# Moving the residual addition of each expert tile from VectorE to GpSimd

### What does this kernel compute?

```python
topk_ids = jnp.argmax(x @ gate_w, axis=-1)
order = jnp.argsort(topk_ids)
sorted_x = (x * scores)[order]
g = ragged_dot(sorted_x, routed_gate_w, tokens_per_expert)
u = ragged_dot(sorted_x, routed_up_w, tokens_per_expert)
d = ragged_dot(silu(g) * u, routed_down_w, tokens_per_expert)
routed_out = d[inv]
...
x = x + gb * (shared_out + routed_out)
```

### What was edited?

VectorE's `m_residual` is gone; `scatter_tile` on GpSimd waits for the gated product, adds the residual with the same operands, and scatters after its own addition has signalled `m_y_sb`.

```diff
             def scatter_tile(t, r):
+                pool.wait_ge(m_y_mul, t.at(1, 1))
+                alone(pool)
+                pl.tensor_tensor(m_y[r % RY], m_y[r % RY], mx[r][:, ROW_Z:ROW_Z + D], ALU.add).then_inc(m_y_sb, 1)
                 pool.wait_ge(m_id_ready, t.at(1, 1))
                 alone(pool)
                 pool.wait_ge(m_y_sb, t.at(1, 1))
...
-            def m_residual(t, r):
-
-                dve.wait_ge(m_y_mul, t.at(1, 1))
-                v.tensor_tensor(m_y[r % RY], m_y[r % RY], mx[r][:, ROW_Z:ROW_Z + D], ALU.add).then_inc(m_y_sb, 1)
-
             def tile(t, r, first=False):
 
                 old = None if first and r < 4 else (t.plus(-4), (r - 4) % R)
                 if not (first and r < 1):
                     m_activate(t.plus(-1), (r - 1) % R, old)
-                if old is not None:
-                    m_residual(*old)
...
             m_activate(*last(1), last(4))
-            m_residual(*last(4))
-            m_gated(*last(3))
-            m_residual(*last(3))
-            for n in (2, 1):
+            for n in (3, 2, 1):
                 m_gated(*last(n))
-                m_residual(*last(n))
```

### Where does the old version spend its time?

The page is one execution under the profiler, slowest core; times in us unless marked ns, Lnnn a source line. Parts: engine busy times, 40 slices in busy tenths (PEclk is TensorE's granted clock), DMA queues, the critical chain, the costliest instruction groups (busy, mean ns, idle before and its releaser), DMA issues.

```text
span 908.2 us, 18704 instructions
## 1 busy us (share of the span) xinstructions
PE 841.7 (93%) x5753; PEld 387.0 (43%) x5754; DVE 630.8 (69%) x2207; ACT 682.6 (75%) x1124; POOL 223.3 (25%) x297
## 2 busy tenths in 40 slices
PE   4599999999999999999999999999999857999994
PEld 2223434343434443434443434434343344666662
DVE  7555959686867777686859595968673464666763
ACT  1398988888898988897979798888889603666652
POOL 2000121212213030303121212121211222565653
PEclk8599999999999999999999999999999967999998
DMA  3996010101001010101010101010100244555551
GB/s 101 327 303 196 2 53 2 54 11 45 30 25 48 9 54 1 54 1 54 1 54 1 54 1 54 1 54 1 48 20 31 92 149 132 155 156 150 158 143 39
DMA packets 42113, 65.05 MB, mean 72 GB/s; under 512 B 5038, under 2 KB 31815, under 8 KB 42000
## 3 DMA queue, kind: packets, MB, share of 16 engines
q1 hardware_dynamic: 35168, 46.32, 18.1%
q0 software_dynamic: 6656, 16.93, 5.2%
q10 hardware_dynamic: 176, 0.40, 0.1%
HBM read 40.11 MB, written 24.56 MB: 71 GB/s over the span
## 4 chain that ended last, share of the span: by engine, by line
PE 76%; DVE 14%; issue 4%; ACT 2%; DMA 1%; SPq 1%; POOL 0%; DVEq 0%; POOLq 0%; ACTq 0%
PE pv L1266 21%; PE sc L1255 13%; PE sc L1443 7%; PE ps_a L1200 5%; DVE stack L764 4%; PE ps_c L1339 3%; PE pv L1274 3%; PE ps_a L1216 3%; PE ps_a L1330 2%; PE ps_a L1331 2%; PE ps_c L1459 2%; PE ps_c L1300 2%; PE ps_a L1459 2%; PE pv L1450 2%; DVE ffn_t L890 2%
## 5 line engine op out<-in xcount | busy, mean ns | idle before, releaser
L546 ACT ACTIVATE arena<-sc 128x1024 f32<-128x1024 f32 x512 | 511.4, 1036 | 95.9 <-PE sc L1255 95.9
L1266 PE MATMUL pv<-arena,vx 128*16 128x512 f32 x2048 | 270.8, 601 | 0.3 <-ACT arena L546 0.2
L1255 PE MATMUL sc<-arena 32*128 32x512 f16 x1024 | 182.5, 387 | 5.4 <-ACT arena L546 3.6
L1255 PEld LDWEIGHTS sc<-arena 32*128 32x128 f16 x1024 | 45.4, 91 | 219.4 <-issue 127.1
L517 POOL DMA_INDIRECT out<-o_tok,m_id x80 | 78.7, 984 | 69.5 <-issue 40.1
L1443 PE MATMUL sc<-wgu,qk_sq 128*128 x160 | 84.2, 609 | 0.3 <-DVE qk L1120 0.3
L489 POOL DMA_INDIRECT expert_rows<-rows,place_i x64 | 64.0, 1000 | 76.5 <-DVE rows L902 51.3
L628 ACT ACTIVATE qk<-sc 128x256 f32<-128x256 f32 x80 | 30.7, 384 | 50.4 <-PE sc L1443 50.4
L1114 DVE SCALAR_TENSOR_TENSOR qk<-qk,sc 128x256 f32<-128x256 f32 x80 | 33.7, 421 | 49.5 <-ACT qk L628 49.4
L718 DVE TENSOR_TENSOR qk<-ps_a,wn_all 128x256 f32<-128x256 f32 x61 | 25.8, 422 | 60.1 <-ACT qk_sq L551 60.1
L473 POOL TENSOR_SCALAR score<-score 128x4 f32<-128x4 f32 x16 | 5.2, 324 | 221.1 <-ACT score L575 221.1
(11 more groups left out here) (239 smaller groups left out, 1374.7 us busy)
## 6 DMA issues: line engine op xcount, KB each, us to landing
stack<-expert_rows SPq DMA_DIRECT2D x51, 194.0 KB
expert_rows<-tmp_c SPq DMA_DIRECT2D x2, 3104.0 KB, 24.8
mod_c<-mod_rows SPq DMA_DIRECT2D x16, 256.0 KB
wgu<-in_L_ffn_routed_gate_w SPq DMA_DIRECT2D x1, 4096.0 KB, 24.2
wgu<-in_L_ffn_routed_up_w SPq DMA_DIRECT2D x1, 4096.0 KB, 35.4
hT<-expert_rows SPq DMA_DIRECT2D x10, 194.0 KB
h_a<-expert_rows SPq DMA_DIRECT2D x10, 194.0 KB
vx<-expert_rows SPq DMA_DIRECT2D x10, 194.0 KB
```

Source lines behind the costliest of these rows:

```text
L546: nc.scalar.activation(probs[s % NP], sc[s % 2][:, :], ACT.Exp, scale=c_reg).then_inc(exp_done, 1)
L1255: last = te.matmul(sc[s % 2][:, n * N:(n + 1) * N], qks[p][q, 1, g, t * 128:(t + 1) * 128], qks[p][q, 0, g, :], start=True, stop=True)
L1266: last = te.matmul(pv[g % 2][32 * j:32 * j + 16, :], vx[p][:, t, g * HG + j, :], probs[(2 * u + j // 2) % NP][:, j % 2 * N:(j % 2 + 1) * N ...
```

### How fast was the old version?

| | before |
|---|---|
| median of 3 runs | 908.1 us (907.49 to 908.64) |
| profiled execution | 910.04 us, span 908.2 us |
| busy of the span: PE / DVE / ACT / POOL | 841.7 (93%) / 630.8 (69%) / 682.6 (75%) / 223.3 us (25%) |
| busy from 768 to 840 us (72 us): PE / DVE / ACT / POOL | 71.77 / 50.17 / 45.47 / 42.46 us |
| scatters of the expert stage | 80, the first begins at 766.70, the last at 899.17 us |

### Did it help?

Slower: a run takes 6.0% more time than it did.

| | before | after |
|---|---|---|
| median | 907.8 us (906.29 to 908.64, 4 runs) | 961.58 us (960.35 to 963.69, 4 runs) |
| profiled execution, its span | 910.04 us, 908.2 us | 960.35 us, 958.5 us |
| first scatter to last scatter | 766.70 to 899.17: 132.5 us | 763.39 to 949.47: 186.1 us |
| last scatter to the end of the span | 9.0 us | 9.0 us |

The ratio of after to before is 1.0601 (95% interval 1.0581 to 1.0622): 54 us slower. The two spans differ by 50.3 us only, because the attention stage of the profiled run before ended some 3 us later than after. Between the first and the last scatter the expert stage took 53.6 us more, which is the whole loss.

The account below looks back on a forecast made before the run. It took GpSimd, at 2.17 us per tile over TensorE's 1.64 us, to bound the expert stage: 79 periods add 39 us, the tail about 1 us, so 908 + 40 = 948 us, range 920 to 970.

Parts of the forecast that it names:

- Exposed preparation: On GpSimd, the scatter's own preparation, about 0.7 us, would no longer overlap the scatter before; entered as 0.75 us per tile.
- The sum: GpSimd's expert-stage period: 0.98 + 0.1 + 0.34 + 0.75 = 2.17 us; 79 periods make 171.4 us, 39 us more.
- The strongest way to the other side: Preparation still overlaps; GpSimd needs 1.62 us per tile, time stays 908 us; chance within 0.2% 0.07, faster 0.04.
- Size of the add: GpSimd's residual add per tile: a quarter of 1.08 us is 0.27, with some fixed part 0.34 us.
- the step from scatter to add: On GpSimd, the time between a scatter and the next add, estimated at 0.1 us per tile.
- The extra 1 us for the tail: At the end of the expert stage, the last tile would add about 1 us.
- the four result buffers: In the expert stage, they would pass GpSimd's delay (2.17 us against 1.64 us) back to VectorE and TensorE.
- What VectorE gained: VectorE's residual add, 0.28 us, stands off TensorE's path, so removing it frees time that nothing waits for.

### Why was the prediction right in direction and too low in size?

**The main cause.** After the change the kernel took 961.58 us in place of 907.8 us, because GpSimd sets the pace of the expert stage with 2.33 us per tile, where TensorE had set it with 1.64 us. Of this period 0.84 us is a gap between the add and the scatter, because the scatter waits for a sum that GpSimd has only just signalled. Before the change 71 of the 80 scatters also began 0.83 to 0.87 us after their sum, but VectorE formed that sum while GpSimd was busy with the scatter before, and scatter and idle time together still fitted into TensorE's 1.64 us. Now scatter, add and gap stand in a row on one engine. With the adds made one tile ahead, so that each scatter waits for an older sum, the gap was 0.17 us and the kernel took 913.15 us in place of 961.58 us; before the change it took 907.37 us in the same series. With VectorE still adding and an add of the same size on GpSimd whose result nothing uses, it took 908.09 us.

**Exposed preparation.** The prediction read from the trace before that a scatter begins 0.85 us after VectorE's add, an ordinary GpSimd instruction only 0.17 us after its releaser, and a queued scatter 0.30 us after the one before it. It concluded that the scatter has some 0.7 us of preparation which hides when the scatter's waits are met early, and that the new order would bare it. That held: 0.84 us measured. The sum entered 0.75 us, less than the 0.85 us read from the rows, without saying why; the rows as read would have given the gap. The strongest way to the other side, that the preparation would still overlap, did not come about; it did as soon as the add ran one tile ahead. What the chip does in the 0.67 us (0.84 - 0.17) no row tells; shown is only that they go when the sum is older, and that a sum of VectorE that comes late bares them as well: 0.84 us in the run with the unused add.

**Size of the add.** Forecast 0.34 us, measured 0.47 us. This is the largest mis-sized term: 79 x 0.13 = 10 us. The estimate took a quarter of a 128x512 GpSimd multiplication (1.08 us) and a small fixed part. With only one column added the instruction took 0.21 us, so the fixed part is large, and the other 127 columns cost 2.1 ns each ((0.47 - 0.21) / 127). The trace before had only hints of it: GpSimd's 128x4 additions of a constant took 0.24 us, but its 128x4 powers (each element of one tile raised to that of another) 1.04 us. If the fixed part of the multiplication was the same, it was also cheaper per column (an estimate: (1.08 - 0.21) / 511 = 1.7 ns); its second operand was one broadcast value per row and tile, not a full tile, and whether that is the reason was not tried. The Trainium skill, "GPSIMD Engine Reference", section 3.1 "Elementwise — side-by-side cycle accounting", gives 4497 ns for an f32 addition of 2048 columns on GpSimd. Divided by the columns that is, as an estimate, 2.2 ns each; the 2.1 ns measured here agree.

**The sum.** Forecast 79 x 2.17 = 171 us between first and last scatter, measured 186.1 us. Of the 15 us missing, 10 are the add, 7 the gap (79 x 0.09), and about 3 the scatter (0.99, not 0.98) and three longer gaps (1.14 and 2.45 us before a scatter, 0.34 us before the add at the turn from the unrolled tiles to the loop), whose cause no row shows; the step from scatter to add gave 6 back, 0.02 us and not 0.1. That 948 us came within 14 us of the time is thus partly luck, since this error offset about a third of the others. The extra 1 us for the tail was not there: from the last scatter's start to the end it is 9.0 us in both.

**How the delay travels back.** The prediction let the four result buffers hold back VectorE and TensorE. That step was wrong. VectorE shows no wait for a landed scatter between 768 and 840 us after the change. The signal that frees an input buffer had moved to GpSimd together with the add, so SyncE's loads waited for GpSimd (31 times, 37.5 us in that stretch), and TensorE waited for the loads. The end is the same, since GpSimd's period sets the rate, whichever buffer runs out first.

**What VectorE gained.** As forecast, nothing came of the time that VectorE was relieved of: TensorE's matmuls of gate and up had shown no idle time that a shorter VectorE could have taken away.

### What carries over to other kernels?

A busy share of 25%, or 59% in the stage itself, is not room to spare: here a scatter, an add and the short gaps between them took 1.65 us per tile even in the good order, as long as TensorE's period. Read the engine's shortest period when it has a queue of work, and ask what fills the gaps between its instructions. Before work is put in front of an instruction with a long preparation, see whether that instruction will then wait for the work itself; if so, run the work one tile ahead. Do not size a short elementwise instruction as a share of a large one: a quarter of 1.08 us was 0.27 us and the add took 0.47 us. Measure the same operation at two sizes, as one column (0.21 us) and 128 columns (0.47 us) did here.

### What did the runs show of the hardware?

With an unused 128x128 add on GpSimd ahead of each scatter, VectorE's residual add took longer. A group of VectorE before, and two in that run:

```profile
L1134 DVE TENSOR_TENSOR o_tok<-o_tok,stack 128x128 f32<-128x128 f32 x50 | 14.3, 286 | 0.0
L1139 DVE TENSOR_TENSOR o_tok<-o_tok,stack 128x128 f32<-128x128 f32 x50 | 17.3, 346 | 0.0
L1133 DVE TENSOR_TENSOR o_tok<-ps_a,stack 128x128 f32<-128x128 f32 x30 | 8.5, 283 | 0.0
```

The residual add, with both inputs in SBUF, took 0.346 us on average in this group (0.382 to 0.398 us in the other three) against 0.286 us before. Those that began 0.01 to 0.32 us after GpSimd's add took 0.32 to 0.62 us and ended 0.15 to 0.17 us after it, however late they began: one of 0.46 us ended at 803.24, GpSimd's add at 803.09. Those that began 0.14 to 0.26 us before GpSimd's add kept 0.28 us. So the former were held until GpSimd's add was over, rather than slowed evenly. Seven others of 0.43 to 0.63 us ended 0.05 to 0.07 us before GpSimd's add began; why, no row shows. The product by the gate, with one input in PSUM, stayed at 0.283 us (0.284 before), and GpSimd's add kept its 0.47 us but for one of 0.56 us, ahead of which VectorE's had begun by 0.03 us.

The Trainium skill, "SBUF — State Buffer", section "Who interferes with whom", says that a VectorE instruction with two SBUF inputs contends with a GpSimd instruction that reads SBUF, and not with one that only writes it. The trace agrees on the first, with 0.46 us beside GpSimd's add against 0.286 us before; no run here has the second. In this kernel it cost nothing (908.09 us against 907.37 us), as VectorE was not on the path.
